# Value projections of causal and latent heads: two or three in one window, or one in each of two or three windows

## The chip, the cores and the metric

The kernel runs on one core of a Trainium2 chip. The metric is the device time of one execution in microseconds (us); lower is better.

## The reference, cut to what matters

A decoder layer stack with post-normalisation works on 4 sequences of 512 tokens with 128 features: windowed self attention, cross attention, routed attention ("light" and "heavy" heads), block-causal attention with 16 heads of 64, an attention whose keys are the 512 tokens and 154 context tokens ("latent", 16 heads of 64), and a mixture of 8 experts. The change touches the two 16-head attentions only. What they compute, for one sequence:

```
q, k, v = x_n @ Wq, x_n @ Wk, x_n @ Wv            # 16 heads of 64; latent: k, v also from the context
attn = softmax(q k^T / 8)                          # causal: a token sees its own and earlier 32-token frames
x = layernorm(x + (attn @ v) @ Wo + bias)
```

In the latent stage the keys and values are those of 512 + 154 tokens.

## The kernel before, in words

The kernel makes two passes, and each pass works on two sequences (j = 0 and 1). A pass goes through self, cross, light, heavy, causal and latent attention and the experts.

In the causal and latent stages the 16 heads of a sequence are taken in pairs; a pair is called a duo. There are 32 duos in a pass: 0 to 7 causal of sequence 0, 8 to 15 causal of sequence 1, 16 to 23 latent of sequence 0, 24 to 31 latent of sequence 1. The steps of a duo overlap with those of the duos before and after it:

- "duo project": TensorE projects queries and keys of the next duo (L1282, L1283; for the latent duos a narrow second piece for the context, L1280). ScalarE writes the high half in 16 bits (L1507, L1508, L1505), VectorE the low half (L1862, L1864, L1860).
- "duo score": scores, query tile by query tile (L1305, masks L1310), three items for a causal duo and six for a latent one; VectorE takes their row maxima (L1874).
- "duo peaks": GpSimd splits the maxima into two 16-bit parts (L2182, L2183); for latent duos VectorE first takes the least of two (L1880).
- "duo crest": TensorE turns the maxima (L1317) and ScalarE copies them (L1521).
- "duo dots": the scores again, transposed and less the maxima (L1330, L1335), three items for a causal duo and six for a latent one; ScalarE takes the exp (L1530).
- "duo sum": products with the values (L1354), while GpSimd adds up the exps (L2195, L2196, L2198; latent L2201, L2205, L2210). ScalarE takes the result over (L1535).
- "den": the denominators (L1366, L1368), their reciprocal on VectorE (L1886), and the division on GpSimd (L2217).

The values of a whole stage and sequence are projected ahead, in "duo value" items, which this text calls fillings. One filling projects two tiles of 128 tokens for 512 of the 1024 value columns (half c, four duos): two matmuls on TensorE (L1292, four records in the trace) into two banks of PSUM, and one copy by ScalarE (L1514; two copies, L1516 and L1517, for the tiles 4 and 5, which are the context). A causal half has two fillings (k = 0 and 1), a latent half three. Causal values of sequence 0 are made elsewhere. That leaves 4 + 6 + 6 = 16 fillings in a pass.

The order of all steps is one list, sorted by a planned time: `across_put(n, at, ...)` puts a step at time 12 n + at. The stretch of 12 planned units that begins with duo n's first score is called window n here. All engines go through the same list, each doing its own part in that order; so an engine that waits holds back its later steps. In window n stand scores of duo n, crest, dots and sums of duo n - 1, the denominators of duo n - 2 and the project of duo n + 1. Of a causal window the planned times are: scores 0, 1.5 and 6.6; crest 1.4; dots 2.8, 5.9 and 9.0; denominators 2.81; project 5.2. Of a latent one: scores every 2 units from 0; crest 1.4; dots every 1.6 from 2.4; denominators 2.41; project 5.2 and 7.1.

Projects, scores, dots, fillings and a few rarer items ("normal", "end a", "end b", "expert features", "expert logits") share three pairs of PSUM banks in a ring: an item takes the pair of the item three before it in the list and waits until that one is emptied (by VectorE for projects, scores and end b, by ScalarE for dots and fillings). Crests and denominators have a bank of their own.

Rarer work also stands in the list, for instance normalisations on VectorE ("norm" with "norm2", L1736 and its neighbours) in windows 11 and 19, "end b" in windows 10, 18 and 26, the item "normal" (transposed normalised tokens) in windows 12 and 20, and the first expert steps in windows 27 and 28.

Of the kernel before, what the change touches and what calls it, by code (L numbers as in the profile page):

```python
# [135 lines left out]
def decoder(nc, i, out):  # L136
# [9 lines left out]
    with ctx:  # L146
# [374 lines left out]
        for g in range(len(all_heads) + 3):  # L521
# [6 lines left out]
            for t in range(slots):  # L528
# [8 lines left out]
                if summed:  # L537

                    n, parts = len(summed[0].products), 1 if summed[1] == summed[0].units - 1 else slots
# [6 lines left out]
                if turned:  # L546
                    n = len(turned[0].tiles)
# [12 lines left out]
        def across_put(w, at, *what):  # L560
            across.append((span * w + at, what))
# [26 lines left out]
        for st in (causal, latent):  # L588
            for j in range(J):
                n = first_duo[st.name, j]  # L590
                w = n + 9
                across_put(w, 10.6, "end a", st, j)
                across_put(w + 1, 3.2, "end b", st, j)
                across_put(w + 1, 8.2, "end2", st, j)
                if st is latent:
                    if j == 0:
                        across_put(w + 2, 1.2, "expert features", latent, 0)
                        across_put(w + 2, 6.2, "expert logits", latent, 0)
                        across_put(w + 3, 1.2, "expert weights", latent, 0)
                    across_put(n - 7, 3.0, "context", st, j)  # L600
                    across_put(n - 7, 7.0, "context2", st, j)
                if (st, j) != (causal, 0):
                    if st is causal:
                        across_put(1, 1.0, "norm", st, j)
                        across_put(1, 5.0, "norm2", st, j)
                        across_put(2, 4.4, "normal", st, j)
                    else:
                        across_put(n - 5, 1.0, "norm", st, j)
                        across_put(n - 5, 5.0, "norm2", st, j)
                        across_put(n - 4, 4.4, "normal", st, j)  # L610
                    pairs = 2 if st is causal else 3
                    for k in range(pairs):
                        across_put(n - 2, (1.2, 4.4, 8.6)[k], "duo value", st, j, 0, k)
                        across_put(n + 2, (1.2, 4.4, 8.6)[k], "duo value", st, j, 1, k)
        order.append(("border across", causal))
        order += [what for _, what in sorted(across, key=lambda e: e[0])]
        KEEPS = ("normal", "duo value", "end a", "expert features")
# [1677 lines left out]
```

## Time and profile before

| | |
|---|---|
| Time, median of 3 runs | 2293.19 us |
| Lowest and highest run | 2286.41 and 2293.7 us |
| Profiled execution, own time | 2299.26 us |
| Span of its instructions | 2297.6 us |
| Granted TensorE clock, mean | 0.916 |
| Busy share: TensorE, VectorE, ScalarE, GpSimd | 87%, 56%, 38%, 37% |

The span runs from the first to the last instruction of the program; the profiled execution's own time is 1.7 us longer. A granted clock of 1.00 is 2.4 GHz and 0.50 is 1.2 GHz. PE is TensorE, DVE VectorE, ACT ScalarE, POOL GpSimd. Times in the rows are counted from the start of the span, and L1292 is line 1292 of the kernel.

### The profile page before, as it was taken

What the parts mean: (1) busy time and instruction counts of PE and PEld (TensorE: products, weight loads), DVE (VectorE), ACT (ScalarE), POOL (GpSimd) and SP (SyncE); (2) the same over time, 40 slices, a digit from 0 to 9 for tenths busy, and PEclk for the clock granted to TensorE, in tenths of its full rate; (3) what the DMA queues carried; (4) which work ended last, traced back from release to release, by engine and by line L of the source; (5) the groups of instructions that cost most, each with busy time, mean ns of one, the idle gap of its engine ahead of it and who ended that gap; (6) DMA issues with size and microseconds to landing.
All of it is one profiled execution on the core that took longest, in us unless ns stands there. A gap on an engine that the chain in (4) does not pass through costs nothing. (4 is left out here: it accounts for less than half of the span.)

```text
span 2297.6 us, 33088 instructions
## 1 busy us (share of the span) xinstructions
PE 2008.4 (87%) x12772; PEld 851.2 (37%) x12772; DVE 1292.2 (56%) x2673; ACT 884.0 (38%) x1492; POOL 854.1 (37%) x1130
## 2 busy tenths in 40 slices
PE   7888777899999998979788987778999999989798
PEld 2322444444333332325523224454443333323255
DVE  5644774466666556625446447844666665565344
ACT  2544434243434433422135444332434344334221
POOL 2320322144346674750023203211443466746500
PEclk7989879899999999989968698788999999999899
DMA  3000000100001000000030000001000010000000
GB/s 110 1 1 1 1 1 1 44 1 1 1 1 56 1 1 1 1 1 1 11 110 1 1 1 1 1 1 44 1 1 1 1 56 1 1 1 1 1 1 10
DMA packets 24401, 27.03 MB, mean 12 GB/s; under 512 B 2885, under 2 KB 20398, under 8 KB 23726
## 3 DMA queue, kind: packets, MB, share of 16 engines
q1 hardware_dynamic: 24238, 24.83, 3.5%
q8 instruction: 106, 1.74, 0.3%
q14 instruction: 57, 0.47, 0.1%
HBM read 23.77 MB, written 1.05 MB: 11 GB/s over the span
## 5 line engine op out<-in xcount | busy, mean ns | idle before, releaser
L1874 DVE TENSOR_REDUCE peaks<-psum 128x2 f32<-128x1024 f32 (+3 forms) x320 | 308.3, 973 | 318.3 <-PE psum L1305 215.6
L1530 ACT ACTIVATE arena<-psum 128x1024 f32<-128x1024 f32 (+2 forms) x288 | 280.9, 975 | 287.3 <-PE psum L1335 287.2
L1354 PE MATMUL psum<-arena,v_arena 128*64 128x512 f32 (+4 forms) x1280 | 302.0, 559 | 0.4
L1886 DVE RECIPROCAL hx<-psum 128x512 f32<-128x512 f32 x64 | 214.9, 3358 | 119.0 <-PE psum L1368 119.0
L1330 PE MATMUL psum<-qk 64*128 64x512 f16 (+4 forms) x1920 | 235.2, 351 | 30.3 <-DVE qk L1864 10.4
L2205 POOL TENSOR_TENSOR arena<-arena 128x512 f32<-128x512 f32 x192 | 239.6, 1269 | 58.2 <-ACT arena L1530 53.0
L2217 POOL TENSOR_TENSOR o_arena<-o_arena,hx 128x512 f32<-128x512 f32 x64 | 81.1, 1267 | 424.6 <-DVE hx L1886 424.6
L1305 PE MATMUL psum<-qk 64*128 64x512 f16 (+4 forms) x2304 | 213.8, 306 | 10.8 <-DVE qk L1864 7.9
L1819 DVE TENSOR_REDUCE peaks<-psum 128x4 f32<-128x616 f32 (+2 forms) x160 | 150.5, 947 | 129.3 <-PE psum L983 62.6
L2166 POOL TENSOR_SCALAR arena<-arena,rden 128x128 f32<-128x128 f32 (+1 forms) x160 | 84.1, 526 | 307.6 <-DVE rden L1912 307.4
L2140 POOL TENSOR_TENSOR rstd<-ve,neg_half 128x4 f32<-128x4 f32 x40 | 40.6, 1016 | 356.1 <-DVE ve L1730 349.3
L1305 PEld LDWEIGHTS psum<-qk 64*128 64x128 f16 x2304 | 83.5, 95 | 165.4 <-issue 106.5
L2150 POOL TENSOR_SCALAR_AFFINE_SELECT arena<-arena 128x256 f32<-128x256 f32 x192 | 72.9, 407 | 181.1 <-ACT arena L1588 180.1
L1330 PEld LDWEIGHTS psum<-qk 64*128 64x128 f16 (+1 forms) x1920 | 70.4, 94 | 183.6 <-issue 69.9
L1622 ACT ACTIVATE arena<-psum,negmax 128x128 f32<-128x128 f32 (+1 forms) x160 | 61.9, 388 | 158.7 <-DVE negmax L1899 158.3
L1243 PE MATMUL psum<-x_t,w_b 128*128 128x512 f32 x256 | 115.9, 594 | 3.0 <-DVE arena L2052 3.0
L1354 PEld LDWEIGHTS psum<-arena,v_arena 128*64 128x64 f32 (+1 forms) x1280 | 66.7, 136 | 114.9 <-issue 104.2
L1588 ACT ACTIVATE arena<-psum 128x768 f32<-128x768 f32 (+1 forms) x96 | 82.9, 881 | 48.2 <-PE psum L1013 47.5
L1507 ACT ACTIVATE qk<-psum 128x512 f16<-128x512 f32 x64 | 38.2, 597 | 151.1 <-PE psum L1283 151.1
L1653 ACT ACTIVATE arena<-psum 128x512 f32<-128x512 f32 x72 | 43.0, 597 | 136.7 <-PE psum L1243 131.4
L1104 PE MATMUL psum<-qk 128*128 128x128 f32 (+1 forms) x320 | 81.9, 356 | 14.9 <-ACT arena L1622 12.6
L1899 DVE TENSOR_REDUCE negmax<-psum 128x1 f32<-128x128 f32 (+1 forms) x160 | 50.3, 315 | 67.2 <-PE psum L1104 62.8
(301 smaller groups left out, 3429.6 us busy)
## 6 DMA issues: line engine op xcount, KB each, us to landing
w_b<-in_w_e SPq DMA_DIRECT2D x4, 1024.0 KB, 6.9
w_b<-in_w_qkv SPq DMA_DIRECT2D x2, 1536.0 KB, 9.9
w_a<-in_w_kv SPq DMA_DIRECT2D x2, 1024.0 KB, 5.8
x_t<-in_x_t SPq DMA_DIRECT2D x4, 256.0 KB, 3.1
x<-in_x SPq DMA_DIRECT2D x4, 256.0 KB
w_a<-in_w_kvl SPq DMA_DIRECT2D x2, 512.0 KB, 4.5
w_b<-in_w_o SPq DMA_DIRECT2D x2, 512.0 KB, 10.5
w_a<-in_w_ql SPq DMA_DIRECT2D x2, 512.0 KB, 3.6
```

Of the source, the lines that this page charges most:

```text
L1104: mm = pe.matmul(s[:, 0:w], q[:, t * P:(t + 1) * P], keys[:, k0:k0 + w], start=True, stop=True)
L1243: pe.matmul(bk[:, :], w[:, c * P:(c + 1) * P], x_t[j][:, :], start=True, stop=True).then_inc(ln.ready, 1)
L1305: mm = pe.matmul(banks[h][:, c0:c0 + k1 - k0], q[own, a, t * P:(t + 1) * P], keys[own, b, k0:k1], start=(e == 0 and (a, b) == (0, 0)), sto ...
L1330: pe.matmul(banks[h][0:k1 - k * P, c0:c0 + q1 - q0], keys[own, a, k * P:k1], q[own, b, q0:q1], start=(e == 0 and (a, b) == (0, 0)), stop=T ...
L1354: mm = pe.matmul(sums_bank[64 * h:64 * h + 64, q0:q1], v_wide[0:rows_, k, P * p + 64 * h:P * p + 64 * h + 64], dense[n % 2][0:rows_, h, at ...
L1530: act.activation(dense[n % 2][0:rows_, :, c0:c1], psum[0:rows_, at:at + 2, 0:c1 - c0], ACT.Exp).then_inc(duo_exp, 1)
L1588: act.activation(dst, src, ACT.Exp).then_inc(dots_exp, 1)
L1819: dve.tensor_reduce(dst, src, AXX, ALU.max, negate=True).then_inc(quad_peaked, 1)
L1874: ins = dve.tensor_reduce(dst, src, AXX, ALU.max, negate=True)
L1886: dve.reciprocal(share[n % 2], bk[:, :]).then_inc(misc.free, 1)
L2166: pool.tensor_scalar(pr, pr, rden[:, ug % 2, t:t + 1], 1.0, ALU.mult, ALU.mult).then_inc(probs_ready.sem, 1)
L2205: ins = pool.tensor_tensor(t[:, h, :], t[:, h, :], e[:, h, item * S:(item + 1) * S], ALU.add)
```

## The change

Fillings k = 0, 1 (and 2) of a half stood in one window, at 1.2, 4.4 (and 8.6): half 0 in window n - 2, half 1 in window n + 2, where n is the first duo of the stage and sequence. Now filling k stands k windows later than the first one, and each at 4.4.

```diff
                     pairs = 2 if st is causal else 3
                     for k in range(pairs):
-                        across_put(n - 2, (1.2, 4.4, 8.6)[k], "duo value", st, j, 0, k)
-                        across_put(n + 2, (1.2, 4.4, 8.6)[k], "duo value", st, j, 1, k)
+                        across_put(n - 2 + k, 4.4, "duo value", st, j, 0, k)
+                        across_put(n + 2 + k, 4.4, "duo value", st, j, 1, k)
```

The windows that hold fillings, before and after (16 fillings in each pass either way):

| stage, sequence, half | before | after |
|---|---|---|
| causal 1, half 0 | 6, 6 | 6, 7 |
| causal 1, half 1 | 10, 10 | 10, 11 |
| latent 0, half 0 | 14, 14, 14 | 14, 15, 16 |
| latent 0, half 1 | 18, 18, 18 | 18, 19, 20 |
| latent 1, half 0 | 22, 22, 22 | 22, 23, 24 |
| latent 1, half 1 | 26, 26, 26 | 26, 27, 28 |

Items move in every engine's order alike, and so do their places in the ring.

## Rows read from the trace of the kernel before

**Rows 1.** The page: busy time, share of the span, instructions.
```profile
PE 2008.4 (87%) x12772; PEld 851.2 (37%) x12772; DVE 1292.2 (56%) x2673; ACT 884.0 (38%) x1492; POOL 854.1 (37%) x1130
```

**Rows 2.** Stretches, windows 6, 7, 11, 19, 21, 22; last 11 of pass two: length, busy, clock.
```profile
494.45:509.68 15.23, 14.66 (x106) 6.20 (x104) 7.86 (x7) 6.76 (x9) 6.12 (x8) 1.00 0.00 1
509.68:520.87 11.19, 11.14 (x98) 4.69 (x97) 7.70 (x7) 4.72 (x7) 4.75 (x6) 1.00 0.01 1
...
567.47:582.98 15.51, 11.50 (x99) 4.79 (x98) 14.20 (x24) 4.72 (x7) 7.71 (x11) 0.98 0.00 0
...
705.58:729.70 24.12, 21.02 (x137) 6.71 (x136) 16.96 (x25) 8.49 (x12) 15.05 (x15) 0.93 0.34 104
...
750.02:769.48 19.46, 19.36 (x136) 6.21 (x135) 11.64 (x11) 8.50 (x12) 13.95 (x14) 1.00 0.00 1
769.48:795.32 25.84, 25.21 (x149) 8.05 (x148) 11.40 (x11) 11.52 (x16) 14.36 (x14) 1.00 0.00 1
...
1717.73:1733.22 15.49, 11.48 (x99) 4.79 (x98) 14.20 (x24) 4.72 (x7) 7.69 (x11) 0.98 0.00 0
```

**Rows 3.** TensorE's waits, first pass, 430 to 1000 us: total, times, longest.
```profile
PE psum L1330 <- ACT ho L1521: 4.7, 9, 0.7
...
PE psum L1292 <- DVE y L1891: 3.9, 2, 2.0
PE psum L1330 <- DVE qk L1860: 3.9, 1, 3.9
...
PE psum L1280 <- DVE qk L1864: 3.0, 1, 3.0
PE psum L1305 <- DVE peaks L1874: 1.5, 2, 1.0
```

**Rows 4.** Timeline of window 22: start, duration, engine, line [wait before, releaser].
```profile
773.26 1.02 ACT L1514 ACTIVATE v_arena<-psum 128x1024 f32<-128x1024 f32 x1 [1.31 <-PE psum L1292]
...
774.18 0.59 ACT L1521 ACTIVATE ho<-psum 128x512 bf16<-128x512 f32 x1
...
774.83 0.82 PE L1330 MATMUL psum<-qk 64*128 64x512 f16 x6 [0.63 <-ACT ho L1521]
...
776.99 3.36 DVE L1886 RECIPROCAL hx<-psum 128x512 f32<-128x512 f32 x1 [1.52 <-PE psum L1368]
...
778.42 1.98 PE L1292 MATMUL psum<-w_a,xn_t 128*128 128x512 f32 x4
780.26 1.17 DVE L1874 TENSOR_REDUCE peaks<-psum 128x2 f32<-128x1024 f32 x1
...
783.26 0.82 PE L1330 MATMUL psum<-qk 64*128 64x512 f16 x6
```

**Rows 5.** Timelines of window 11, ScalarE, TensorE, VectorE and GpSimd.
```profile
575.23 1.02 ACT L1530 ACTIVATE arena<-psum 128x1024 f32<-128x1024 f32 x1
...
581.13 0.50 PE L1330 MATMUL psum<-qk 64*128 64x256 f16 x6 [3.97 <-DVE qk L1864]
...
577.12 2.63 DVE L1736 TENSOR_SCALAR xs<-x,mv,rstd 128x128 f32<-128x128 f32 x2
...
580.39 0.68 DVE L1864 TENSOR_TENSOR qk<-psum,qk 128x512 f16<-128x512 f32 x1
...
577.07 1.80 POOL L2195 TENSOR_TENSOR arena<-arena 128x768 f32<-128x768 f32 x1
```

**Rows 6.** VectorE's normalisations, line 1736: least, median and longest ns.
```profile
L1736 DVE TENSOR_SCALAR x<-y,mv,rstd x96: 331/341/1294, 102.3 to 2293.5; 128x128 f32<-128x128 f32 x96
```

**Rows 7.** Timelines of window 19, ScalarE, VectorE and GpSimd.
```profile
716.19 1.03 ACT L1530 ACTIVATE arena<-psum 128x1024 f32<-128x1024 f32 x1
...
717.91 1.42 DVE L1736 TENSOR_SCALAR xs<-x,mv,rstd 128x128 f32<-128x128 f32 x1
...
717.99 1.26 POOL L2205 TENSOR_TENSOR arena<-arena 128x512 f32<-128x512 f32 x1
```

**Rows 8.** Stretches behind waits in windows 11 and 26; granted clock third from last.
```profile
582.30:585.70 3.40, 3.40 (x27) 1.55 (x24) 1.00 (x2) 0.08 (x1) 1.65 (x3) 0.50 0.00 0
...
872.50:875.90 3.40, 3.40 (x6) 0.87 (x5) 2.25 (x9) 0.00 (x0) 2.60 (x3) 0.50 0.00 0
```

## The prediction, made before the change was run

> **What bounds the kernel now.** I read the page first, then a table of the stretches from one duo's first score matmul to the next duo's, then TensorE's waits over the causal and latent stages, then the timeline around the waits. TensorE is busy for most of the span [rows 1]. In an ordinary causal window it works 11.14 of 11.19 us and in an ordinary latent one 19.36 of 19.46 [rows 2]: there nothing else counts. So the fillings, which are TensorE work that is neither added nor removed, cost the same wherever they stand, and only the idle time of TensorE around them can move. That time is listed by cause [rows 3], for the first of two passes; window 11 has 15.51 us in the first and 15.49 in the second [rows 2], and the other windows repeat as closely, so I work per pass and double.
>
> **What a filling costs.** Window 6 holds two, window 7 none: 15.23 - 11.19 = 4.04 us, of which 0.57 is a wait; 1.73 us each. Window 22 holds three, 21 none: 25.84 - 19.46 = 6.38, less a 0.63 wait, 1.92 us each [rows 2, 4]. Per pass 10 of 16 fillings go to another window (7, 11, 15, 16, 19, 20, 23, 24, 27, 28); the other six stay in theirs but now all stand at 4.4.
>
> **a. The crest wait.** The filling at 1.2 stands just ahead of the crest. ScalarE works in order: it copies that filling (773.26, 1.02 us) and only then the crest (774.18), and the first dots of the window wait 0.63 us for it [rows 4]. Over the pass TensorE waits 4.7 us for this copy, nine times [rows 3]; six of the nine are the windows with a filling at 1.2 (three causal at 0.57, three latent at 0.63, 3.6 us), the rest lies at expert work that stays. At 4.4 the copy comes after the crest. Windows 6 and 14 then meet what ordinary causal windows meet there, GpSimd's split of the peaks, a few hundredths of a us. I take 3.5, bounds 3.4 and 3.6.
>
> **b. Window 11, where a filling now stands.** TensorE waits 3.97 us there, until 581.13, for VectorE's halves of the next duo [rows 5]. VectorE is late because of the four normalisations that precede the halves. Its last two took 2.63 us together, between 577.12 and 579.75, where one takes 0.33 at least [rows 5, 6]: they ran against a GpSimd add that began at 577.07 (1.80 us). That add waits for the exp of the second dots (575.23 + 1.02 = 576.25).
> The filling stands between the denominators and the project, so it delays project, second dots and that exp by 1.73, but not the reciprocal or the normalisations, whose inputs are older. TensorE comes to its wait at 577.16 + 1.73 = 578.89 instead of 577.16. If VectorE ends as before, 2.24 of the wait is left and the filling is simply hidden: gain 1.73. But the add cannot start before 577.98 now, so the last two normalisations should take about 0.66, the halves end 1.97 earlier, and TensorE is released at 579.16: wait 0.3, gain 3.7. Bounds 1.7 and 3.97; I take 3.7, since the order of these instructions fixes it.
>
> **c. The clock behind it.** After that wait the granted clock is 0.50 of 2.4 GHz, that is 1.2, for 3.40 us with TensorE busy throughout [rows 8]; it then does half the work, a loss of 1.7. With 0.3 us of waiting instead of 3.97 I expect no fall. Bounds 0 and 1.7; I take 1.7.
>
> **d. Window 19.** The same picture: TensorE waits 2.99 us for halves [rows 3] behind normalisations. The filling brings it there 1.92 later. The last normalisation took 1.42 against a GpSimd add at 717.99 that waits for an exp ending at 716.19 + 1.03 = 717.22, both of the third dots and so 1.92 later with the filling [rows 7]; at 0.33 it ends 1.09 sooner. 1.92 + 1.09 = 3.0 covers the wait. I take 2.9, bounds 1.9 and 2.99.
>
> **e. Its clock.** Window 19 is 24.12 - 19.46 = 4.66 above the ordinary one [rows 2]; 2.99 is the wait, 1.67 the slow clock (0.93 over the window). I take 1.7, bounds 0 and 1.7.
>
> **f. Window 16** has one wait of 0.96 for VectorE's maximum (the longest in that group [rows 3]) shortly after the place where a filling now stands; a filling there brings TensorE 1.92 later. I take 0.9, bounds 0 and 0.96.
>
> **What I cost at nothing.** Windows 7, 15, 20, 23, 24 and 28 only pay their filling, as their old windows did. The ring is covered by the fillings that stand at 4.4 already: in window 22 the one at 778.42 waited for nothing and nothing after it did [rows 4]. If that cover goes, the price is rival D's. Window 27 also gets a filling and has a wait of 3.87 [rows 3], but there VectorE's work of the expert logits starts from a TensorE product behind the filling, so both move and I count no gain. ScalarE, which copies each filling for 1.02 us [rows 4], has 4.72 busy of 11.19 and 8.50 of 19.46 in ordinary windows [rows 2]. The wait of 2.0 us at the remaining filling of windows 18 and 26, for "end b" [rows 3], keeps its distance to its cause and stays; in window 26 a slow clock follows it [rows 8], in window 18 none, so this may go either way by 1.7 each; zero in the sum. Waits of projects on VectorE are untouched elsewhere, no queue of DMAs is passed, nothing is added to one.
>
> **Sum.** 3.5 + 3.7 + 1.7 + 2.9 + 1.7 + 0.9 = 14.4 per pass, 28.8 for two. By the low bounds 3.4 + 1.7 + 1.9 = 7.0, or 14.0 in all; by the high ones 3.6 + 3.97 + 1.7 + 2.99 + 1.7 + 0.96 + 1.7 (window 26) = 16.6, or 33.2. The profiled execution took 2299.26 (span 2297.6 and 1.7 around it), so it would take 2270.5; it stands 6.1 above the median of the runs shown, and taken from that median, 2293.19, the forecast is **2264**.
>
> **Rivals.**
> B. *VectorE ends no sooner.* If GpSimd gets its turn first again, or the normalisations are slow for another reason, windows 11 and 19 gain only the filling's length, and waits of 2.2 and 1.1 may keep the clock falling: 3.5 + 1.7 + 1.9 + 0.9 = 8.0 per pass, 16.0: 2277. The durations that end with the GpSimd instruction beside them [rows 5, 7] speak against it. The Trainium skill ("SBUF — State Buffer", section "Who interferes with whom") says that the two engines share one port pair as an exclusive lock and that issue order decides who blocks: by that rule this rival is what happens wherever the add is issued first.
> C. *The waits move with the filling,* as in window 27: what VectorE is late with would itself come after the filling. Then only a and f stay, 4.4 per pass: 2284. Against it: reciprocal and normalisations are ahead of the filling's place in the order and of its inputs.
> D. *Slower: the ring.* With a filling in the ring, three items back from a latent window's third dots now stands a score whose maximum VectorE takes only after its reciprocal of 3.36 us (776.99). In window 22 that maximum ends at 780.26 + 1.17 = 781.43 and the dots start at 783.26: 1.83 of slack [rows 4]. If in the newly filled windows VectorE were so late that each of the 20 lost more than 28.8 / 20 = 1.44 us, the change would cost time; with a whole reciprocal exposed, 20 x 3.36 - 28.8 = +38: 2332. It needs VectorE over 3 us later than in window 22, and in window 20, where the "normal" item joins the filling, it has no extra work.
> E. *The crest wait is want of banks.* Then a fails, for the fillings use the same ring: 10.9 per pass, 21.8: 2271. The row has ScalarE's copy end just where the wait ends [rows 4], not a bank. The Trainium skill ("Perfetto Trace Analysis", section "Optimization Strategy") reads a gap that repeats on the engine that should be saturated as a possible sign of too little PSUM for the next tile; by that rule E holds.
> F. *Nothing net:* slow-clock stretches elsewhere fall differently once all later work is shifted, or small new waits eat the gain; 2293. The runs shown lie 7.3 apart, which is what I allow for that.
>
> **How the numbers follow.** Forecast 0.64, B 0.15, C 0.06, E 0.04, F 0.06, D 0.05. Low end of the range: 2293.19 less 33.2, less half the 7.3 between runs: 2256. High end: less 14.0, plus half of it: 2283. That leaves out C, F and D, 0.17. About 0.3%, 6.9 us, is what a measurement of this kernel tells from no change. Forecast, B and E lie beyond that, C at 8.8 just so, two thirds of it counted: faster 0.87; F and a part of C same, 0.08; slower D, 0.05.
>
> **What would show it.** In the profile after: no wait for the crest's copy in windows 6, 10, 14, 18, 22 and 26; windows 10 and 18 shorter by one and two fillings; window 11 near 13.3 us and window 19 near 21.4 with a filling in each; full clock at the start of window 12; GpSimd's second-dots add in window 11 starting after the normalisations. Wrong would be: halves still late by over 2 us in windows 11 and 19 (B or C), first dots still waiting (E), or waits of third dots for peaks in the filled windows (D).

## The result and the profile after

The changed kernel takes 2261.58 us (median of 4 runs, 2257.53 to 2271.45) against 2293.44 before: a ratio of 0.9874, interval 0.9833 to 0.9914. The forecast was 2264, the direction and the size hold. The profiled execution of the changed kernel took 2271.45 us, the slowest of its four runs. Here and in the table below a median is over all runs, while a ratio leaves out slow ones (over 1.5% above the fastest run of their kernel), so it can differ a little from the quotient of the medians.

The page has the same counts of instructions and the engines' busy times almost as before [rows 1]:

```profile
PE 2002.9 (88%) x12772; PEld 849.1 (37%) x12772; DVE 1291.0 (57%) x2673; ACT 884.9 (39%) x1492; POOL 853.9 (38%) x1130
```

The causal and latent stages as a whole, from the first score of duo 0 to that of duo 31, in both passes; first of the kernel before, then of the changed one (length, then busy time of TensorE, its weight loads, VectorE, ScalarE, GpSimd; third from last the granted clock):

```profile
431.90:977.20 545.30, 519.37 (x3614) 190.47 (x3616) 330.05 (x396) 217.62 (x299) 288.15 (x283) 0.98 0.04 11
1582.10:2127.40 545.30, 519.37 (x3612) 190.50 (x3612) 330.10 (x396) 217.54 (x299) 288.08 (x283) 0.98 0.04 11
```

```profile
438.30:966.20 527.90, 512.27 (x3612) 188.34 (x3612) 329.26 (x396) 217.92 (x299) 287.95 (x283) 1.00 0.04 12
1571.50:2099.40 527.90, 512.25 (x3612) 188.34 (x3612) 329.30 (x396) 217.90 (x299) 287.95 (x283) 1.00 0.04 12
```

17.4 us less per pass: TensorE's idle time went from 25.9 to 15.6 (10.3 less), and its busy time, for the same matmuls, from 519.4 to 512.3 (7.1 less), which is clock: 0.98 and 1.00 over the stage. Two passes give 34.8; this execution spent 6.4 of it again before the first causal window (438.3 against 431.9), where nothing was changed and the mean granted clock was 0.84 against 0.86.

Windows 6, 7, 11, 12, 18, 19, 21 and 22 of the changed kernel, the same columns:

```profile
500.90:513.86 12.96, 12.85 (x103) 5.45 (x102) 7.86 (x7) 5.74 (x8) 6.12 (x8) 1.00 0.01 1
513.86:526.76 12.90, 12.85 (x102) 5.44 (x101) 7.86 (x7) 5.74 (x8) 5.44 (x7) 1.00 0.00 1
570.95:584.13 13.18, 12.93 (x102) 5.45 (x101) 12.16 (x24) 5.74 (x8) 7.18 (x8) 1.00 0.00 0
584.13:596.18 12.05, 12.00 (x104) 5.35 (x103) 7.83 (x7) 5.86 (x9) 5.20 (x7) 1.00 0.00 1
...
675.54:699.50 23.96, 21.89 (x145) 7.30 (x144) 15.89 (x23) 9.40 (x12) 11.74 (x10) 1.00 0.00 1
699.50:721.82 22.32, 21.38 (x141) 6.92 (x140) 17.79 (x27) 9.63 (x13) 15.13 (x15) 1.00 0.46 142
744.17:763.63 19.46, 19.36 (x138) 6.20 (x136) 11.65 (x11) 8.49 (x12) 13.95 (x14) 1.00 0.00 1
763.63:785.00 21.37, 21.27 (x140) 6.88 (x140) 11.53 (x11) 9.52 (x13) 14.20 (x14) 1.00 0.00 1
```

Read them against [rows 2]. A window with one filling is an ordinary one plus 1.7 (causal) or 1.9 us (latent; 2.0 in windows 20, 24 and 28, whose filling holds the context tiles). Window 11 took 15.51 without a filling and takes 13.18 with one; window 12 is at full clock. Window 19 went from 24.12 to 22.32, 0.9 more than forecast. TensorE's waits, as in [rows 3]:

```profile
PE psum L1317 <- POOL peaks_x L2183: 4.2, 4, 2.4
...
PE psum L1292 <- DVE y L1891: 3.9, 2, 2.0
PE psum L1330 <- DVE qk L1860: 3.4, 1, 3.4
PE psum L1330 <- DVE qk L1864: 1.4, 2, 1.2
PE psum L1330 <- ACT ho L1521: 0.9, 2, 0.7
PE psum L1368 <- POOL arena L2210: 0.6, 2, 0.4
PE psum L1305 <- DVE peaks L1874: 0.5, 1, 0.5
```

The crest's copy now costs 0.9 in two places instead of 4.7 in nine, the project's wait of 3.0 (L1280) and the 0.96 for a maximum are gone, end b's two waits of 2.0 stay. New are a fourth wait for the split of the peaks (3.7 us in three before) and two waits for GpSimd's sums (L2210).

Window 22 around its crest, to be read with [rows 4] (timeline of ScalarE and TensorE: start, time from the first one's start to the last one's end, engine, line, operation, count, and in brackets the wait before it):

```profile
765.99 0.59 ACT L1521 ACTIVATE ho<-psum 128x512 bf16<-128x512 f32 x1
...
766.64 0.82 PE L1330 MATMUL psum<-qk 64*128 64x512 f16 x6
```

The dots follow the crest's copy (765.99 + 0.59 = 766.58) with no wait. Window 11, the same view of VectorE, GpSimd and TensorE, to be read with [rows 5]:

```profile
579.16 2.03 DVE L1736 TENSOR_SCALAR xs<-x,mv,rstd 128x128 f32<-128x128 f32 x4
...
581.84 0.68 DVE L1864 TENSOR_TENSOR qk<-psum,qk 128x512 f16<-128x512 f32 x1
...
581.53 1.81 POOL L2195 TENSOR_TENSOR arena<-arena 128x768 f32<-128x768 f32 x1 [0.93 <-ACT arena L1530]
...
582.58 0.50 PE L1330 MATMUL psum<-qk 64*128 64x256 f16 x6 [0.21 <-DVE qk L1864]
```

The add waits for its exp until 581.53; by then the four normalisations, 2.03 us together instead of 4.07, are over, and 0.21 of the 3.97 is left.

### The profile page after: what moved, and what is told of

Read it like the earlier page. It is cut to its first block, busy times and chain, and to the rows that moved or that the text cites. A ratio compares the mean times of both kernels' runs of the same rounds, so it can differ in the third digit from the quotient of the medians.

```text
span 2269.9 us, 33088 instructions
## 1 busy us (share of the span) xinstructions
PE 2002.9 (88%) x12772; PEld 849.1 (37%) x12772; DVE 1291.0 (57%) x2673; ACT 884.9 (39%) x1492; POOL 853.9 (38%) x1130
## 4 chain that ended last, share of the span: by engine, by line
PE 31%; DVE 7%; issue 6%; POOL 3%; ACT 3%; POOLq 0%; DVEq 0%; ACTq 0%
PE psum L1354 5%; PE psum L1330 3%; PE psum L1305 3%; PE psum L1034 2%; PE psum L1243 1%; PE psum L1377 1%; PE psum L1292 1%; DVE hx L1886 1%; PE psum L1368 1%; PE psum L1282 1%; PE psum L1335 1%; DVE route L1950 1%; PE psum L1062 1%; PE psum L1283 1%; PE psum L971 1%
## 5 line engine op out<-in xcount | busy, mean ns | idle before, releaser
L1354 PE MATMUL psum<-arena,v_arena 128*64 128x512 f32 (+4 forms) x1280 | 297.0, 551 | 0.4
L1330 PE MATMUL psum<-qk 64*128 64x512 f16 (+4 forms) x1920 | 232.5, 348 | 15.0 <-DVE qk L1860 6.8
L1305 PE MATMUL psum<-qk 64*128 64x512 f16 (+4 forms) x2304 | 211.3, 303 | 8.9 <-DVE qk L1864 7.9
```

What stands on the lines that cost most here:

```text
L1305: mm = pe.matmul(banks[h][:, c0:c0 + k1 - k0], q[own, a, t * P:(t + 1) * P], keys[own, b, k0:k1], start=(e == 0 and (a, b) == (0, 0)), sto ...
L1330: pe.matmul(banks[h][0:k1 - k * P, c0:c0 + q1 - q0], keys[own, a, k * P:k1], q[own, b, q0:q1], start=(e == 0 and (a, b) == (0, 0)), stop=T ...
L1354: mm = pe.matmul(sums_bank[64 * h:64 * h + 64, q0:q1], v_wide[0:rows_, k, P * p + 64 * h:P * p + 64 * h + 64], dense[n % 2][0:rows_, h, at ...
```

## The experiments

Ratios are against the kernel before, run on the same chip. Waits are those of one profile of each kernel.

| run | what it is | median us | before | ratio, interval |
|---|---|---|---|---|
| e1_crest | before, no filling at 1.2 | 2286.55 | 2291.85 | 0.9971, 0.9942 to 1.0001 |
| e2_two | before, two fillings moved to windows 11 and 19 | 2273.05 | 2291.85 | 0.9906, 0.9869 to 0.9943 |
| e3_rest | changed, those two moved back | 2287.53 | 2291.85 | 0.9972, 0.9939 to 1.0005 |
| e4_adds | before, GpSimd's adds later | 2275.94 | 2291.85 | 0.9926, 0.9892 to 0.9961 |
| e5_norm2 | before, normalisations behind the project | 2284.35 | 2294.89 | 0.9962, 0.9908 to 1.0016 |
| e6_first | changed, filling ahead of end b | 2252.10 | 2294.89 | 0.9867, 0.9789 to 0.9945 |
| e7_not27 | changed, window 27's filling in 25 | 2259.85 | 2294.89 | 0.9881, 0.9764 to 0.9998 |
| e8_again | changed | 2266.82 | 2294.89 | 0.9871, 0.9819 to 0.9923 |
| e9_both | changed, fillings of 18, 26 and 27 re-placed | 2234.01 | 2297.19 | 0.9743, 0.9675 to 0.9811 |
| e10_again | changed | 2265.22 | 2297.19 | 0.9899, 0.9863 to 0.9936 |

**e1_crest.** 

> The kernel before with the first filling of each half moved from 1.2 to 4.4 in its own window; no filling changes its window. My theory (ScalarE's order holds the crest's copy behind the filling's copy): the wait of the first dots of 0.57 us in windows 6, 10 and 14 and of 0.63 us in windows 18, 22 and 26 goes to 0 to 0.1, windows 11 and 19 keep their waits of 3.97 and 2.99; 3.5 us less per pass, 7 us in all, unless slow-clock stretches elsewhere fall differently (1.7 us each). Rival E (want of banks): the waits stay at 0.6, the time stays.

```diff
-across_put(n - 2, (1.2, 4.4, 8.6)[k], "duo value", st, j, 0, k)
-across_put(n + 2, (1.2, 4.4, 8.6)[k], "duo value", st, j, 1, k)
+across_put(n - 2, (4.4, 4.45, 8.6)[k], "duo value", st, j, 0, k)
+across_put(n + 2, (4.4, 4.45, 8.6)[k], "duo value", st, j, 1, k)
```

Its waits for the crest's copy and for halves in the first pass:

```profile
PE psum L1330 <- DVE qk L1864: 5.2, 2, 4.0
...
PE psum L1280 <- DVE qk L1864: 3.0, 1, 3.0
...
PE psum L1330 <- ACT ho L1521: 0.4, 2, 0.2
```

The six crest waits are gone (this row ends at 985 us, just ahead of one more of 0.7 that every kernel here has), no bank was added, and the waits of windows 11 and 19 are as before: step a is the order on ScalarE, and rival E falls. The trace of the kernel before says the same: the banks that the first dots of window 22 take, three items back in the ring, had been read by VectorE until 770.35 + 1.23 = 771.58, over 3 us before the dots began at 774.83. The Trainium skill ("Perfetto Trace Analysis", section "Optimization Strategy") offers too little PSUM as one possible cause of a repeating gap. Here the gap, 4.7 us in all before, had another. The time moved 5.3 us at the median against 7 forecast, and its interval just includes no change; in its profile the stage took 542.9 and 541.8 us in the two passes against 545.3 before, 2.4 and 3.5 less where 3.5 was forecast.

**e2_two and e3_rest.** 

> The kernel before with two of the 16 fillings of a pass moved: the second one of window 10 to window 11 and the second one of window 18 to window 19; every other filling stays, at its old planned time. My theory (the filling fills the wait and lets VectorE end sooner): the wait in window 11 falls from 3.97 to about 0.2, window 11 is about 13.2 us long, window 12 about 12.05 with full clock; the wait of 2.99 in window 19 goes; the crest waits stay. About 9 to 10 us less per pass, 18 to 20 in all. Rival B (VectorE ends no sooner, the filling's length alone is hidden): waits of 2.2 and 1.1 stay, 3.6 less per pass and 7 in all, more only by the clock. Rival C (waits move along): no change.

> The changed kernel with those two fillings put back: both fillings of windows 10 and two of the three of window 18 stand in their old windows (one behind the other at 4.4), the other fillings are spread. My theory: windows 11 and 19 have their old waits, 3.97 and 2.99, and the slow clock behind them; the crest waits and the 0.96 of window 16 are gone. 4.4 us less than before per pass, about 9 in all, which with the run of the two alone adds up to the change. If spreading the rest is what pays, 20 us or more here.

```diff
+away = k == 1 and n in (8, 16)
-across_put(n + 2, (1.2, 4.4, 8.6)[k], "duo value", st, j, 1, k)
+across_put(n + 2 + away, (1.2, 4.4, 8.6)[k], "duo value", st, j, 1, k)
```

```diff
+home = k == 1 and n in (8, 16)
-across_put(n + 2 + k, 4.4, "duo value", st, j, 1, k)
+across_put(n + 2 + k - home, 4.4 + 0.05 * home, "duo value", st, j, 1, k)
```

Windows 11 and 19 of e2_two, with one filling each, and its window 10, which keeps the filling at 1.2:

```profile
572.01:585.19 13.18, 12.92 (x102) 5.44 (x101) 12.41 (x24) 5.74 (x8) 7.35 (x9) 1.00 0.01 1
703.71:725.13 21.42, 21.31 (x140) 6.88 (x138) 16.01 (x25) 9.52 (x13) 14.88 (x15) 1.00 0.40 124
556.51:572.01 15.50, 13.41 (x105) 5.84 (x106) 10.11 (x18) 6.43 (x9) 4.00 (x3) 1.00 0.00 1
```

At the medians two of 16 fillings bring 18.8 us of the change's 32 (18 to 20 expected), e3_rest with all the others 4.3 (9 expected), and its interval includes no change; 0.9906 x 0.9972 = 0.9878 is close to the ratio of the whole. In e3_rest the waits went and stayed as expected, but more slow clock came with them: its window 11 is 16.54 us long in the first pass (15.51 before), its window 27 30.20 (27.37 in the changed kernel, with the same filling). Window 11 is as long as in the changed kernel, window 19 has 21.42, which is what I had forecast for it. One thing I had not expected: window 10 is only 0.25 us shorter than before, though it lost a filling of 1.73, since VectorE's halves behind end b now come 1.5 us late. A filling at 1.2 covers nothing there; one at 4.4, between the denominators and the project, does. In window 18 the wait for end b fell from 1.96 to 0.95, which I had not expected either.

**e4_adds.** 

> The kernel before; in windows 11 and 19 GpSimd's first adding-up step waits until VectorE has made the halves of the next duo; no filling moves. My theory (the normalisations are long because they run against GpSimd): the last two normalisations of window 11 take about 0.35 us each instead of 1.84 and 0.88, the wait of 3.97 falls to about 2.0; in window 19 two of them are free and the wait of 2.99 falls to 1 to 1.9. 3 to 4 us less per pass, 6 to 8 in all, plus what the clock gives back. If the normalisations take that long by themselves: the waits stay at 3.97 and 2.99 and nothing is gained.

```diff
 pool.wait_ge(duo_exp, duo_dots_done(n, item))
+if item == 1 and n in (10, 18):
+    pool.wait_ge(duo_halved, nth["duo project", st.name, n + 2, 0])
```

Windows 11, 19 and 20:

```profile
573.94:587.12 13.18, 11.21 (x99) 4.68 (x98) 12.16 (x24) 4.72 (x7) 6.15 (x7) 1.00 0.00 1
708.73:728.20 19.47, 19.37 (x136) 6.20 (x135) 13.96 (x25) 8.49 (x12) 12.55 (x13) 1.00 0.42 130
728.20:751.70 23.50, 21.75 (x142) 7.33 (x142) 11.53 (x11) 9.76 (x14) 16.41 (x16) 0.93 0.00 1
```

The timeline of VectorE, GpSimd and TensorE in its window 11:

```profile
582.15 2.03 DVE L1736 TENSOR_SCALAR xs<-x,mv,rstd 128x128 f32<-128x128 f32 x4
...
585.64 1.81 POOL L2197 TENSOR_TENSOR arena<-arena 128x768 f32<-128x768 f32 x1 [2.06 <-issue]
...
585.56 0.50 PE L1330 MATMUL psum<-qk 64*128 64x256 f16 x6 [1.93 <-DVE qk L1864]
```

With no filling moved, keeping GpSimd away halves the four normalisations (4.07 to 2.03) and the wait (3.97 to 1.93, expected 2.0). In window 19 the whole 2.99 goes, where I expected 1 to 1.9 to stay; the delayed adds give 1.75 back in window 20, as a wait for the split of the peaks, with slow clock behind it (0.93). That separates the two parts of step b: 2.0 us from GpSimd, 1.7 from the filling's own length. The time fell by 15.9 us at the medians (6 to 8 expected, and what the clock gives back), the stage of the profile by 7.1 in the first pass and 4.0 in the second. There the same wait in window 11 (1.92) was followed by the slow clock, and the window took 14.49 at 0.90. The Trainium skill ("SBUF — State Buffer", section "Who interferes with whom") has the exclusive lock of which rival B spoke. These durations agree with it: before, a normalisation that began at 577.12 beside the add of 577.07 (1.80 us) took 1.84, and with the add held back the last two normalisations took 0.34 each.

**e5_norm2.** 

> The kernel before; the four normalisations of windows 11 and 19 stand right behind the project instead of ahead of it, so VectorE makes the halves first; no filling moves. My theory (the halves are late because of these normalisations): the waits of 3.97 and 2.99 go to 0 to 0.5 and the slow clock behind them with it, without any filling there; 10 us less per pass, about 20 in all. If the reciprocal or GpSimd alone makes the halves late: waits of 2 us or more stay.

```diff
-across_put(n - 5, 5.0, "norm2", st, j)
+across_put(n - 5, 5.3, "norm2", st, j)
```

Windows 11, 12 and 19:

```profile
580.57:591.75 11.18, 11.13 (x98) 4.68 (x97) 10.68 (x21) 4.72 (x7) 6.20 (x7) 1.00 0.00 0
591.75:607.04 15.29, 13.52 (x104) 5.63 (x104) 10.32 (x11) 5.98 (x9) 6.14 (x8) 0.89 0.00 1
716.44:740.47 24.03, 20.95 (x137) 6.63 (x136) 17.68 (x25) 8.49 (x12) 15.78 (x17) 0.93 0.34 104
```

The longest entry of its waits (sum, count, longest):

```profile
PE psum L1305 <- DVE peaks L1874: 4.5, 3, 3.0
```

Window 11 is now without a wait, so the normalisations were what held the halves. But of the expected 20 us only about 9 came (0.0038 of 2294.89), and the interval includes no change: the maxima are late next. Window 12 waits 1.77 for the split of the peaks, with the slow clock behind it, and window 19 waits 3.0 for a maximum instead of for halves. Here a change of VectorE's order passed the wait on, while a filling gave TensorE something to do.

**e6_first, e9_both and the changed kernel again.** 

> The changed kernel with the filling of windows 18 and 26 at 3.1, ahead of end b, instead of 4.4 behind it. If a filling pays by standing between what an engine waits for and where TensorE needs it: the wait of 1.96 us for end b's addition in windows 18 and 26 goes, 3.9 us less per pass than the changed kernel, about 8 in all, so 0.984 of the time before. If the wait moves with the filling or to the next ring item (the project): no change against the changed kernel.

> The changed kernel once more, on the same chip as the other three, as their measure: 0.987 of the time before. [...]

> The changed kernel with the filling of windows 18 and 26 at 3.1, ahead of end b, and the filling of window 27 at 6.25, right behind the expert logits. If a filling pays wherever it stands between the start of VectorE's work and the place where TensorE needs it: the waits of 1.96 are gone, and in window 27 the wait of 3.4 falls by a filling to about 1.5; 3.9 + 1.9 = 5.8 us less per pass than the changed kernel, about 12 in all or 0.982 of the time before, give or take slow clock. If window 27's wait moves along wherever the filling stands: 3.4 stays and only the first 3.9 are gained.

> The changed kernel as a measure on the same chip: 0.987 of the time before, with waits of 1.96 in windows 18 and 26 and 3.4 in window 27.

```diff
-across_put(n + 2 + k, 4.4, "duo value", st, j, 1, k)
+across_put(n + 2 + k, 3.1 if st is latent and k == 0 else 4.4, "duo value", st, j, 1, k)
```

```diff
-across_put(n + 2 + k, 4.4, "duo value", st, j, 1, k)
+across_put(n + 2 + k, 3.1 if st is latent and k == 0 else 6.25 if n + k == 25 else 4.4, "duo value", st, j, 1, k)
```

The first diff is e6_first, the second e9_both. Windows 18 and 27 and the first pass's stage of e9_both (window 26 is like 18, 21.81 us):

```profile
671.36:693.16 21.80, 21.70 (x144) 7.37 (x142) 15.88 (x23) 9.41 (x12) 11.78 (x10) 1.00 0.00 1
...
869.86:895.06 25.20, 23.07 (x152) 8.19 (x150) 19.09 (x36) 10.10 (x14) 14.32 (x14) 1.00 0.00 1
434.10:955.60 521.50, 511.83 (x3614) 188.46 (x3616) 329.13 (x396) 218.19 (x299) 288.30 (x283) 1.00 0.04 12
```

Its wait for the halves in window 27:

```profile
PE psum L1330 <- DVE qk L1860: 1.3, 1, 1.3
```

In e6_first and e9_both windows 18 and 26 are 21.8 instead of 23.96 long: with the filling ahead of end b the two waits of 1.96 are gone. In window 27 a filling behind the expert logits' matmuls takes the wait from 3.4 to 1.33. The stage is 521.5 in e9_both, 6.4 below the 527.9 of the changed kernel (5.8 expected). At 2234.01 us e9_both beats both kernels, the changed one, run beside it at 2265.22, too. Of these 31 us the stages of the two passes show 12.9 (about 12 expected). The rest is not shown to be the edit's: the two profiled executions differ by 24.4 us, of which 10.9 lie ahead of the first causal window, where the two programs are the same (it began at 434.1 and 445.0 us, with a mean granted clock of 0.84 and 0.82 until then). e6_first at 2252.10 has a ratio no better than e8_again's, with a wider interval: in its window 27 the slow clock came back, so of it alone only the waits are shown. The changed kernel again has 0.9871 and 0.9899, with the waits of 1.96 and 3.4 where they were.

**e7_not27.** 

> The changed kernel with the filling of window 27 in window 25 instead. My theory (in window 27 VectorE's work of the expert logits starts behind the filling, so the wait moves along): window 27 still waits 3.4 to 3.9 us and is a filling (1.92) shorter, window 25 a filling longer, time as the changed kernel within 2 us. If the filling hides part of that wait (rival of the point that it gains nothing): the stage is up to 1.9 us per pass longer than in the changed kernel.

```diff
-across_put(n + 2 + k, 4.4, "duo value", st, j, 1, k)
+across_put(25 if n == 24 and k == 1 else n + 2 + k, 4.4, "duo value", st, j, 1, k)
```

Windows 25 and 27:

```profile
819.90:848.34 28.44, 28.34 (x156) 9.84 (x155) 11.51 (x11) 10.23 (x14) 17.39 (x18) 1.00 0.01 1
872.31:899.75 27.44, 22.79 (x150) 7.98 (x148) 19.79 (x36) 9.06 (x13) 15.25 (x16) 0.94 0.00 1
```

The wait in window 27:

```profile
PE psum L1330 <- DVE qk L1860: 3.9, 1, 3.9
```

Window 27 waits 3.9 without the filling and 3.4 with it at 4.4: there the filling hides 0.5 of its 1.92, nearly nothing, as rival C describes it. The windows' lengths don't show this, since the clock is 0.94 here and 1.00 in the first profile of the changed kernel (27.37 long). At 6.25 (e9_both) the wait is 1.33, 2.1 less than with the filling at 4.4. The ratio, 0.9881 against 0.9871 for e8_again, does not tell the two kernels apart.

## Why the prediction was right, and where it was not

- **TensorE is the bound, a filling costs the same anywhere:** right. One filling adds 1.7 us to an ordinary causal window and 1.9 to 2.0 to a latent one.
- **a, the crest:** 3.5 forecast; 3.8 fewer waits (4.7 to 0.9), 3.6 of them in the six windows, 0.2 in window 27. e1_crest shows the cause.
- **b, window 11:** 3.7 forecast, 3.97 - 0.21 = 3.76 measured, by the mechanism forecast: the last halves begin 581.84 - 570.95 = 10.89 us into the window instead of 580.39 - 567.47 = 12.92, 2.03 sooner where 1.97 was forecast. e4_adds shows GpSimd's half of it by itself.
- **c and e, the clock:** right for windows 12 and 19, and this is the term that was mis-sized: 1.7 + 1.7 = 3.4 per pass forecast, 7.1 measured in the first profile, as the slow stretches in windows 26 and 27 went too. Window 26's I had set to nothing because I could not tell which way it would go; window 27's, behind its wait of 3.87, I had not counted at all. They do go either way: in e8_again, the same kernel, windows 18, 26 and 27 had a slow stretch in the first pass and none in the second (window 18 is shown below). Windows 12 and 19 had none in any profile of the changed kernel. The stage of the changed kernel took 532.7 in that pass and 527.9 in the other five profiled.
- **d, window 19:** the wait of 2.99 went as forecast, and the last normalisation took 0.33 instead of 1.42. The step missed what would be late next, a cost that the sum put at nothing: without the third filling in window 18 TensorE reaches the end of that window sooner, and VectorE's normalisations after end b now run against GpSimd's sums (4.12 us for four, 2.05 before, where GpSimd waited for an exp from 701.38 to 703.36). The next maxima, their split and the sums are late, for 0.56 + 0.38 = 0.94 us in window 19. e2_two, which keeps that third filling, has none of it (21.42). e3_rest, which spreads it and leaves window 19 without a filling, has these waits beside the old one of 2.99, so they come from window 18 and not from window 19's filling.
- **f, window 16:** 0.9 forecast, 0.96 measured.
- **Cost at nothing:** windows 7, 15, 20, 23, 24 and 28 have no new wait, so the ring (rival D) did not bind. End b's 1.96 stayed. Window 27 lost 0.47 of its wait and got one of 0.26 for GpSimd's sums.

Together: waits 11.0 forecast and 10.3 found, clock 3.4 and 7.1 in the first profile, 14.4 and 17.4 per pass. The time moved by 31.9 where 28.8 was forecast; the ratio forecast is 2264.4 / 2293.19 = 0.9874, and the three comparisons gave 0.9874, 0.9871 and 0.9899. That the median came within 3 us of 2264 is luck in part: outside of the stages alone, executions of one kernel differed by some 20 us (last section), where I had allowed 7.3.

What was open between forecast and rival B, whether VectorE would end sooner, is settled by window 11 and e4_adds. What stays open is which waits of about 2 us are followed by the slow clock.

Windows 26 and 27 of the kernel before and window 27 of the changed one (its window 26 took 23.96 at 1.00):

```profile
860.76:890.85 30.09, 27.50 (x153) 8.84 (x152) 16.18 (x25) 11.40 (x15) 11.98 (x10) 0.94 0.00 1
890.85:918.66 27.81, 23.26 (x148) 8.11 (x148) 18.63 (x34) 9.06 (x13) 15.03 (x16) 0.88 0.00 1
```

```profile
878.34:905.71 27.37, 23.18 (x153) 8.28 (x152) 19.34 (x36) 10.10 (x14) 14.36 (x14) 1.00 0.00 1
```

The normalisations at the end of window 18 in the kernel before; the timeline of VectorE and GpSimd there in the changed kernel, with TensorE's new wait; then window 18 of e8_again in its first and second pass:

```profile
699.92 2.05 DVE L1736 TENSOR_SCALAR x<-y,mv,rstd 128x128 f32<-128x128 f32 x4
```

```profile
695.97 4.12 DVE L1736 TENSOR_SCALAR x<-y,mv,rstd 128x128 f32<-128x128 f32 x4
...
694.90 5.11 POOL L2205 TENSOR_TENSOR arena<-arena 128x512 f32<-128x512 f32 x4 [0.59 <-ACT arena L1530]
...
701.89 0.40 PE L1317 MATMUL psum<-ident_bf,peaks_x 128*128 128x128 bf16 x4 [0.56 <-POOL peaks_x L2183]
```

```profile
676.19:701.79 25.60, 23.54 (x144) 7.54 (x143) 15.88 (x23) 9.40 (x12) 11.76 (x10) 0.93 0.00 1
1793.49:1817.45 23.96, 21.90 (x145) 7.30 (x144) 15.89 (x23) 9.41 (x12) 11.76 (x10) 1.00 0.00 1
```

## What to carry to other kernels

Where one engine is busy nearly all the time, work that can be moved freely belongs between the moment another engine starts something long and the moment the busy engine needs it: the same filling left a wait of 1.3 us when it stood behind the expert logits' matmuls and one of 3.4 ahead of the project. Ask what moves along with it: at 1.2 the filling delayed the crest, at 4.4 it also held GpSimd's adds back so that VectorE had the field. Reordering the late engine's own work only changed what was late next (e5_norm2); holding back the engine that it took turns with brought 15.9 us at the medians without moving a filling (e4_adds).

## What the runs showed of the hardware

- VectorE's normalisations and GpSimd's adds take turns rather than share: four normalisations took 4.07 us beside GpSimd's adds and 2.03 when the first add was held back, with the add itself at 1.80 and 1.81. Beside that add a normalisation that took 0.34 with the add held back took 1.84, from 577.12 to 578.96, and the add ended at 578.87.
- The same wait of 1.96 us in the same kernel was followed by a stretch at 1.2 GHz in one pass and not in the other, at a cost of 25.60 - 23.96 = 1.64 us. Before the stretch TensorE had waited 1.96 us and then worked at full clock for about 0.7 us.
- Executions of one kernel differ by some 20 us outside of the stages: the stretch from the first score of duo 31 in pass one to that of duo 0 in pass two took 605.3 us at a mean granted clock of 0.84 in the first profile of the changed kernel and 584.8 at 0.88 in e8_again and e10_again, with TensorE busy for 491.0 us against 467.9 and 469.0.
